# Linear layers 2 and 3 of a graph network: stored float16 counts times two float16 table parts

**Profiler page.** The page is one execution under the profiler, slowest core; times in us unless marked ns, Lnnn a source line. Parts: engine busy times, 40 slices in busy tenths (PEclk is TensorE's granted clock), DMA queues, the critical chain, the costliest instruction groups (busy, mean ns, idle before and its releaser), DMA issues.

```text
span 3302.9 us, 219046 instructions
## 1 busy us (share of the span) xinstructions
PE 2918.4 (88%) x88775; PEld 2722.9 (82%) x88775; DVE 2503.1 (76%) x4764; ACT 2057.0 (62%) x3886; POOL 703.6 (21%) x909
## 2 busy tenths in 40 slices
PE   3666665799999998799999997799999899999999
PEld 3555454699989997699989996699999799999999
DVE  8999999777767776677777775689899855565555
ACT  1433333677767776777767774677777555555555
POOL 2222123400011117200011116244444300000000
PEclk7777776999999999899999998799999999999999
DMA  3000000566656762466667663155555488868888
GB/s 74 7 6 6 6 6 20 179 186 182 189 167 185 190 183 68 142 186 187 185 171 188 185 182 56 50 180 183 182 183 184 147 262 265 265 214 246 272 262 252
DMA packets 409174, 518.87 MB, mean 157 GB/s; under 512 B 157279, under 2 KB 280709, under 8 KB 409095
## 3 DMA queue, kind: packets, MB, share of 16 engines
q1 hardware_dynamic: 395757, 498.98, 51.0%
q0 software_dynamic: 4000, 8.20, 2.2%
q10 hardware_dynamic: 9338, 10.73, 1.1%
HBM read 408.98 MB, written 108.72 MB: 157 GB/s over the span
## 4 chain that ended last, share of the span: by engine, by line
PE 70%; DVE 13%; issue 7%; DMA 4%; POOL 3%; ACT 2%; SPq 0%; DVEq 0%; POOLq 0%; ACTq 0%
PE psum L1349 19%; PE psum L1583 17%; PE psum L1367 9%; PE psum L1353 9%; PE psum L1570 6%; PE psum L1550 3%; PE psum L703 1%; DMA tabf<-in_x 1%; PE psum L1558 1%; DMA cells_kept<-arena 1%; DVE Hf L943 1%; DVE Hf L1082 1%; DMA arena<-rows_far,ovcur 1%; DVE Hf L2144 1%; POOL arena L2057 1%
## 5 line engine op out<-in xcount | busy, mean ns | idle before, releaser
L1349 PE MATMUL psum<-tabf,arena 125*32 125x128 f16 x40256 | 1091.8, 220 | 27.9 <-DVE arena L1445 16.0
L1353 PE MATMUL psum<-arena 96*32 96x128 f16 x20928 | 1027.5, 221 | 7.4 <-issue 7.4
L1349 PEld LDWEIGHTS psum<-tabf,arena 125*32 125x32 f16 x40256 | 949.8, 98 | 91.4 <-issue 45.0
L1400 ACT ACTIVATE arena<-psum 128x512 f32<-128x512 f32 x1300 | 775.2, 596 | 340.4 <-PE psum L1353 339.5
L1353 PEld LDWEIGHTS psum<-arena 96*32 96x32 f16 x20928 | 690.5, 95 | 7.7 <-issue 7.7
L1583 PE MATMUL psum<-tabr,cellr 125*125 125x256 f32 x5000 | 623.4, 285 | 6.2 <-ACT cellr L1502 6.0
L1583 PEld LDWEIGHTS psum<-tabr,cellr 125*125 125x125 f32 x5000 | 606.4, 187 | 7.1 <-issue 7.1
L1367 PE MATMUL psum<-arena 128*32 128x129 f32 x10400 | 565.9, 277 | 1.4 <-issue 1.4
L1502 ACT CAST cellr<-arena 125x630 fp32r<-125x630 f16 x500 | 359.7, 720 | 267.4 <-PE psum L1583 255.8
L1502 DVE CAST cellr<-arena 125x630 fp32r<-125x630 f16 x500 | 244.0, 488 | 241.3 <-PE psum L1583 236.0
L1612 ACT CAST arena<-psum 125x500 f16<-125x500 f32 x625 | 356.6, 578 | 100.7 <-PE psum L1550 46.0
(11 more groups left out here) (313 smaller groups left out, 4444.9 us busy)
## 6 DMA issues: line engine op xcount, KB each, us to landing
arena<-cells_kept SPq DMA_DIRECT2D x500, 315.0 KB, 3.5
cells_kept<-arena SPq DMA_DIRECT2D x625, 126.0 KB
arena<-slots_turned_from SPq DMA_DIRECT2D x152, 384.0 KB
tabf<-slots_turned_from SPq DMA_DIRECT2D x150, 384.0 KB, 4.0
arena<-slots_turned_from SPq DMA_DIRECT2D x50, 512.0 KB
tabf<-slots_turned_from SPq DMA_DIRECT2D x50, 512.0 KB
arena<-slots_turned_to SPq DMA_DIRECT2D x152, 96.0 KB
tabf<-slots_turned_to SPq DMA_DIRECT2D x150, 96.0 KB, 4.3
```

The lines of the kernel that those rows point to most:

```text
L1349: pe.matmul(psCell[b][q:q + GW, g * D:(g + 1) * D], fr, rows, start=g == 0 and p == 0, stop=False, tile_position=(0, q), skip_group_check= ...
L1353: m = pe.matmul(psCell[b][q:q + GW, g * D:(g + 1) * D], toB[part][:, here + q:here + q + GW], cur[:, part, g, :], start=g == 0 and 4 * k + ...
L1400: act.activation(msgs[:, SLOT[pos], :, 0:D], psCell[SLOT[pos]].rearrange("p (c d) -> p c d", d=D), ACT.Relu).then_inc(f_msg, 1)
```

**Timings so far.**

| | before |
|---|---|
| time, median of three runs | 3340.25 us |
| span of the profiled execution | 3302.9 us |
| TensorE busy | 2918.4 us (88%) |
| VectorE busy | 2503.1 us (76%) |
| ScalarE busy | 2057.0 us (62%) |
| L1583, products of layers 2 and 3, x5000 | 623.4 us busy |
| L1502, widening, ScalarE x500 and VectorE x500 | 359.7 us and 244.0 us busy |
| L1570, products of layer 1, x2500 | 380.2 us busy |

**Computes.**

```python
h = relu(layernorm(x))
inv_deg = 1 / max(deg, 1)
for i in range(3):
    agg = segment_sum(h[src], dst, num_segments=n) * inv_deg
    h = agg @ Wl[i].T + bl[i] + h @ Wr[i].T
    if i < 2:
        h = relu(h)
x = x + h
```

**Patch.** Layers 2 and 3 no longer widen the counts. Their table, too, is held as two float16 parts, and TensorE reads the loaded counts where they land, in chunks of 25 with four buffers in place of chunks of 10 with five. The values of the table are kept in the range of float16 by a power of two for each layer, computed from bounds on the weights by GpSimd at the start of the first message layer; Wl is multiplied by it and the inverse degree divided by it. The far rows are stored and gathered as both float16 parts, and one float16 product of 256 columns replaces a float32 product of 128 columns.

```diff
-KEPT = 10
-KEPT_BUFFERS = 5
-UNIT = 5
-UNIT_RING = 4
-UNITS = 2 * NT // UNIT
+KEPT = 25
+KEPT_BUFFERS = 4
+CHUNKS = 2 * NT // KEPT
...
-        rows_dram = nc.dram_tensor("rows_of_h", [N, D], F32, kind="Internal").ap()
+        rows_dram = nc.dram_tensor("rows_of_h", [N, LP * D], F16, kind="Internal").ap()
...
-        ovrow = sb("ovrow", [128, D])
-        ovone = sb("ovone", [128, 2, 126])
+        ovrow = sb("ovrow", [128, LP * D], F16)
+        ovone = sb("ovone", [128, 2, 126], F16)
...
             def loads(i):
-                for c in range(UNITS // 2):
-                    for e in range(2):
-                        sp.wait_ge(l_cast[e], kept_chunk(i, l, c) + 1)
+                for c in range(CHUNKS):
+                    sp.wait_ge(l_chunk, kept_chunk(i, l, c) + 1)
                     sp.dma_start(kept[c % KEPT_BUFFERS], cells_dram[bass.ds(i, 1), :, c * KEPT * 126:(c + 1) * KEPT * 126]
...
-        def widen(eng, copy, i, l, q):
...
-                pe.matmul(psA[u][0:P, 0:D], ovone[:, u, 0:P], ovrow[:], start=False, stop=False, skip_group_check=True).then_inc(l_ovd[u], 1)
+                pe.matmul(psA[u][0:P, 0:LP * D], ovone[:, u, 0:P], ovrow[:], start=False, stop=False, skip_group_check=True).then_inc(l_ovd[u], 1)
...
-            def total_kept(i, q):
...
+            def total_kept(i, c):
+                rounds = CHUNKS // KEPT_BUFFERS
+                pe.wait_ge(l_load[c % KEPT_BUFFERS], i * (16 * rounds) + (16 * ((l - 1) * PAIRED * rounds + c // KEPT_BUFFERS + 1)))
+                u, first = divmod(c * KEPT, NT)
                 if first == 0:
                     pe.wait_ge(l_agg, i * 2 + (l * (NT + 1) + u + 2))
-                if first + UNIT == NT:
+                if first + KEPT == NT:
                     far_total(i, u)
-                for k in range(UNIT):
-                    m = pe.matmul(psA[u][0:P, 0:2 * D], cells_r[:, q % UNIT_RING, k, 0:P], TABR[:, first + k].rearrange("p c d -> p (c d)"),
+                for k in range(KEPT):
+                    m = pe.matmul(psA[u][0:P, 0:LP * D], kept[c % KEPT_BUFFERS][0:P, k * 126:k * 126 + P],
+                                  TABL[:, first + k].rearrange("p c d -> p (c d)"),
                                   start=first + k == 0, stop=first + k == NT - 1, skip_group_check=True)
-                m.then_inc(l_unit, 1)
+                m.then_inc(l_chunk, 1)
...
+        def linear_factors(pool):
...
+            for l in range(L1):
+                pool.tensor_scalar(wT[:, LIN_L + l, :], wT[:, LIN_L + l, :], reach[:, 5, l:l + 1], None, ALU.mult).then_inc(s_lin, 1)
...
-                    act.copy((TABR if l else TABL)[:, duo(q), 0, :], H[:, duo(q), :]).then_inc(m_hi, 1)
+                    act.copy(TABL[:, duo(q), 0, :], H[:, duo(q), :]).then_inc(m_hi, 1)
...
-                        act.wait_ge(p_rows, linear_at(l, q))
+                        act.wait_ge(s_tab, l * NB_LOOPS + q // PER + 1)
                         store_rows(act, q // PER)
```

More of the change, by code:

```diff
@@ L177, in build @@
         half = NT * ROW // 2
-        tab_at = (nc.sbuf_base + 31) // 32 * 32
         tabf = sb("tabf", [128, 2 * half])
-        tabr = nc.alloc_sbuf_tensor_at("tabr", [128, NT * 2 * D], F32R, offset=tab_at)
-        TABR = tabr[0:P, :].rearrange("p (t c d) -> p t c d", t=NT, c=2)
         TAB = tabf[0:P, :].bitcast(BF16).rearrange("p (n t c d) -> p n t c d", n=2, t=NT, c=PARTS)
@@ L215, in build @@
         degc = sb("degc", [P, NT])
[L216 to L220, removed]
+        invdeg = sb("invdeg", [P, NT])
+        invdegs = [sb(f"invdegs{l}", [P, NT + 1]) for l in range(L1)]
+        norms = sb("norms", [128, 2 * L1 + 2])
+        widest = sb("widest", [128, L1])
+        growing = sb("growing", [128, L1 + 3])
+        reach = sb("reach", [128, 8, L1])
+        reachi = sb("reachi", [128, 2, L1], I32)
         acc = sb("acc", [P, 2, D])
@@ L251, in build @@
         STAGE_WORDS = PB * 2 * D * 4 + 4 * 128
-        arena_at = (nc.sbuf_base + 31) // 32 * 32
         arena = sb("arena", [128, arena_words])
         kept_words = KEPT * 126 // 2
[L255 to L258, removed]
+        KEPT_AT = 4 * 128
+        assert KEPT_AT + KEPT_BUFFERS * kept_words <= arena_words and CHUNKS % KEPT_BUFFERS == 0
         def carver(memory, words):
@@ L278, in build @@
         carve = carver(tabf[:, 0:(NW + L0) * D], (NW + L0) * D)
-        squares = carve([128, 2 * L0 + 1, D])
+        squares = carve([128, 2 * L0, D])
         bias2 = carve([1, 2 * L0, D])
-        bounds = carve([128, L0 + 1, D])
-        bound, linear_bound = bounds[:, 0:L0], bounds[:, L0]
+        bound = carve([128, L0, D])
         raised = carve([128, L0, D])
@@ L334, in build @@
         curS2 = carve([128, 2 * NT, 2, 2], BF16)
-        kept = [arena[:, STAGE_WORDS + n * kept_words:STAGE_WORDS + (n + 1) * kept_words].bitcast(F16) for n in range(KEPT_BUFFERS)]
+        kept = [arena[:, KEPT_AT + n * kept_words:KEPT_AT + (n + 1) * kept_words].bitcast(F16) for n in range(KEPT_BUFFERS)]
         carve = carver(Hf, NT * D)
@@ L350, in build @@
         ovint = carve([128, RG, PAIRED], I32)
+        squares_lin = carve([128, 2 * L1, D])
+        bias2_lin = carve([1, 2, D])
         carve = carver(Hf, NT * D)
@@ L532, in build @@
         l_load = [sem(f"linear_counts_loaded{n}") for n in range(KEPT_BUFFERS)]
-        l_cast = [sem(f"linear_counts_widened_by_{e}") for e in ("scalar", "vector")]
-        l_unit = sem("linear_unit_summed")
+        l_chunk = sem("linear_chunk_summed")
+        s_norms = sem("linear_weights_squared_and_summed")
+        s_factor = sem("linear_factor_step")
+        s_mean = sem("linear_means_scaled")
         def rows_of_x(dram, sbuf):
@@ L773, in sort_pe @@
             overflow(m)
-            pe.wait_ge(s_square, 6)
+            pe.wait_ge(s_square, 5)
             pe.wait_ge(o_rkc, 2 * NT)
-            pe.matmul(bank[0][:, L0 * D:(L0 + 1) * D], ones[:], squares[:, 2 * L0, :], start=True, stop=True)
             for l in range(L0):
@@ L872, in sort_act @@
             act.wait_ge(s_bound, 1)
-            act.activation(bounds.rearrange("p l d -> p (l d)"), bank[0][:, 0:(L0 + 1) * D], ACT.Sqrt, bias=eps[:], scale=512.0).then_inc(s_root, 1)
+            act.activation(bound.rearrange("p l d -> p (l d)"), bank[0][:, 0:L0 * D], ACT.Sqrt, bias=eps[:], scale=512.0).then_inc(s_root, 1)
             for u in range(2):
@@ L1296, in cells_sp, with power_of_two @@
                     stack(0, slice(NT - 1, NT), 1 + tiles_before(kk, False) + NT - 1)
+        def linear_factors(pool):
+            step = Steps(pool, s_factor)
+            squared = reach[:, 0, :]
+            def power_of_two(to, at, raised, lifted):
+                a = step.did(pool.tensor_scalar(raised, at, 2.0 ** 23, None, ALU.mult))
+                hold(pool, "pool", s_factor, a)
+                a = step.did(pool.tensor_tensor(lifted, at, raised, ALU.add))
+                hold(pool, "pool", s_factor, a)
+                a = step.did(pool.tensor_tensor(to, lifted, raised, ALU.subtract))
+                hold(pool, "pool", s_factor, a)
+            hold(pool, "pool", s_norms, 5)
+            step.did(pool.tensor_scalar(growing[:, L1 + 1:L1 + 3], norms[:, 2 * L1:2 * L1 + 2], 4.0 * 3.0, None, ALU.mult))
+            step.did(pool.memset(growing[:, 0:1], 4.0 * D))
+            a = step.did(pool.tensor_tensor(reach[:, 1, 0:2], norms[:, 0:2], norms[:, L1:L1 + 2], ALU.add))
+            hold(pool, "pool", s_factor, a)
+            a = step.did(pool.tensor_scalar(reach[:, 2, 0:2], reach[:, 1, 0:2], 3.0, None, ALU.mult))
+            hold(pool, "pool", s_factor, a)
+            for l in range(1, L1):
+                a = step.did(pool.tensor_scalar(growing[:, l:l + 1], reach[:, 2, l - 1:l], growing[:, l - 1:l], growing[:, L1 + l:L1 + l + 1],
+                                                ALU.mult, ALU.add))
+                hold(pool, "pool", s_factor, a)
+            a = step.did(pool.tensor_tensor(reach[:, 3, :], growing[:, 0:L1], widest[:], ALU.mult))
+            hold(pool, "pool", s_factor, a)
+            a = step.did(pool.tensor_scalar(squared, reach[:, 3, :], EPS, None, ALU.add))
+            hold(pool, "pool", s_factor, a)
+            power_of_two(reach[:, 3, :], squared, reach[:, 1, :], reach[:, 2, :])
+            a = step.did(pool.tensor_scalar(reach[:, 4, :], reach[:, 3, :].bitcast(I32), -0.5, float((2 * (127 + TOP) + 127) << 22),
+                                            ALU.mult, ALU.add))
+            hold(pool, "pool", s_factor, a)
+            a = step.did(pool.tensor_copy(reachi[:, 0, :], reach[:, 4, :]))
+            hold(pool, "pool", s_factor, a)
+            power_of_two(reach[:, 5, :], reachi[:, 0, :].bitcast(F32), reach[:, 1, :], reach[:, 2, :])
+            a = step.did(pool.tensor_scalar(reach[:, 6, :], reach[:, 5, :].bitcast(I32), -1.0, float(254 << 23), ALU.mult, ALU.add))
+            hold(pool, "pool", s_factor, a)
+            pool.tensor_copy(reachi[:, 1, :], reach[:, 6, :]).then_inc(s_mean, 1)
```

(94 more changed lines are left out.)

**Effect.** The kernel needs nearly the same time, 0.44% less.

The kernel takes 3326.02 us (median of 5 runs, 3319.49 to 3331.13) against 3340.25 us: ratio 0.9956, 95% interval 0.9943 to 0.9968. It is 14 us faster, 0.4%, where 52 us had been forecast; the time lies outside the range of 3264 to 3316 us.

The account below looks back on a forecast made before the run. The prediction took TensorE to bound the kernel in layers 2 and 3. It summed 70 - 15 - 4 - 3 = 48 us of gain, rounded up to 52, for 3288 us, range 3264 to 3316.

Parts of the forecast that it names:

- pace of the products: Layers 2 and 3, TensorE: a tile goes from 6.20 to about 5.5 us with float16 products, 70 us saved over 100 tiles.
- gathers in the steady part: Layers 2 and 3: one far-row buffer exposes a gather wait once per pair of tiles, 50 times, costing 15 us.
- fronts of both layers: Start of layers 2 and 3: longer wait for the first far row, wanted after 25 products not 45, costing 4 us.
- stalls around the result stores: Deeper buffers may absorb stalls around the result stores; for this the gain was rounded up from 48 to 52 us.
- the second case: Gather wait per pair in layers 2 and 3: 0.5 to 0.8 us if fuller queues slow the gathers.
- The DMA queues might hold the loads at 263 GB/s: Layers 2 and 3 stay as long as before and the kernel ends slower, about 3348 us; chance of slower 0.03.
- The widening was not what TensorE waited for, so taking it away counts for nothing: Layers 2 and 3: widening on ScalarE and VectorE goes, but TensorE did not wait for it; nothing counted.
- The new arithmetic at the start costs 3 us: Early in the kernel: the arithmetic for the scale was put at 3 us of added time.

**Why the prediction was wrong.**

The direction was right and the size was not: 52 us were forecast and 14 us measured.

The main cause of the small gain is one buffer for the gathered far rows. TensorE's products of layers 2 and 3 became faster, but GpSimd starts the gather for the next pair of target tiles only when the second far product of the pair before has read that buffer, and the gather is back some 6 us later, while a tile now needs 5.6 us. With the rows moved on to a second buffer by ScalarE, and nothing else changed, no tile behind a layer's front waits, a tile takes 5.57 us, and the steady parts of the two layers take 534.9 us in place of 569.1: the wait cost 34 us, where 15 had been forecast. The fronts are 2.8 us longer in that kernel, so that layers 2 and 3 shrink from 643.8 to 612.3 us in the traces. It takes 3286.88 us, 0.9845 of the time before in place of 0.9956, or 37 us less; 31.5 us of that stand in the two layers, and the rest is not located.

The account, from the traces of the changed kernel and of the kernel before profiled a second time (first to last product of layers 2 and 3: 643.8 against 661.1 us):

| term | forecast, us | measured, us | how it is worked out |
|---|---|---|---|
| pace of the products | -70 | -63 | a tile 6.20 us before, 5.57 us without any wait, times 100 |
| gathers in the steady part | +15 | +34 | 48 tiles of layer 2 last 280.9 us, of layer 3 288.2 us, against 267.5 us at 5.57 |
| fronts of both layers | +4 | +13 | first product to second far product, 17.5 and 16.4 us, above the 8.3 us of full pace, less the 4.1 us lost before |
| stalls around the result stores | -4 | -3 | before, layer 3 was 315.3 us long against 312.0 of layer 2; the waits beside the stores after the change are counted under gathers |
| between the two layers | 0 | +2 | 33.8 us before, 35.4 us after |
| layers 2 and 3 | -55 | -17 | 643.8 against 661.1 us |

Of the 38 us by which layers 2 and 3 miss the forecast, 19 are the wait for the gathers, 9 the fronts and 7 the pace.

- *TensorE bounds these layers, and float16 takes each product from 0.120 to 0.109 us.* Right in kind: with the wait gone, 50 products and a far product take 5.57 us. The forecast of about 5.5 us was rounded down, which made 70 us of 63: four products in 0.44 us are 0.110 us each, and 51 of them 5.6 us. (The 0.38 us of a far row before is the length shown for two passes; of the tile's 6.20 us it took about 0.2.) The Trainium skill, "TensorE: Matmul & The Clock Gate", section "Back-to-back issue gap", gives N / 2.4 + 2.5 ns for an isolated product of N columns at full clock, and other figures for a sustained stream; as an estimate the first is 109 ns for 256 columns, and the trace of this stream agrees with it (5.57 us for 51 products).
- *The wait for the gather becomes exposed once per pair of tiles.* The mechanism was named, and it is the mechanism; the step that failed is its size, "I count 15 us", where it cost 34. The forecast had two cases, 0.1 us per pair with the gather landing as before and 0.5 to 0.8 us with a slower one, and the sum took 0.3 us, between them. Measured were 0.7 us per pair, 48 times: the second case. The landing went from 4.1 to 4.4 and 4.6 us in layers 2 and 3, and what the loop takes past the 5.6 us of a tile goes straight to TensorE. In layer 3 one such wait, of 2.3 us beside a result store, was followed by a tile of 7.3 us at a granted clock of 0.79.
- *The first far row of each layer costs 4 us more.* It cost 13. With the far product after 25 products and not 45 the waits were 4.7 and 4.8 us (0.2 and 0.5 before), already more than the 2 us per layer of the forecast, and the forecast left out what comes behind them: the clock. After the wait the granted clock was 0.65 and 0.79 in the next 8 to 9 us, and the second tile took 8.6 and 7.3 us in place of 5.6. With the far product moved back to the place after 45 products, the wait in layer 2 was 2.6 us and the tile after it 7.3 us.
- *The DMA queues might hold the loads at 263 GB/s.* They did not: with the wait for far rows gone the queues ran at 295 and 304 GB/s, near the 306 that had been worked out as a ceiling, with no wait for counts.
- *The widening was not what TensorE waited for, so taking it away counts for nothing.* The traces bear it out: TensorE had waited 6.0 us in all for widened counts, four times, 5.1 us of it at the fronts of the layers, where it now waits 4.3 us for the table.
- *The new arithmetic at the start costs 3 us.* The first message layer began at 630.3 us in place of 624.9. From the last one-hot of the sort to there it is 63.6 us against 61.0, so about 3 us; of the other 2.8 us, 1.6 stand in the last stretch of the sort, in which GpSimd now squares more of the linear weights (18.2 us against 16.7; that this is the cause is not shown), and 1.2 ahead of it. Outside layers 2 and 3 the changed trace is 7 us longer in all, but its message layers, 1405 us, lie within the spread of the changed kernel and three others that differ from it only in layers 2 and 3 (1401 to 1407 us), so that this part is not put down to the change.

Open: what sets the landing time of a gather. In layer 2 it was 4.1 us at 265 GB/s before, 4.4 at 281, 4.8 at 291 to 295 with the second buffer, which would fit the rate, but also 4.8 at 272 GB/s with loads in chunks of 10, and 4.1 at 277 GB/s with the far product ahead of a tile's last five products. The Trainium skill, "DMA: Bandwidth & Descriptors", section "Latency and other measured facts", says that a lighter load on HBM makes the fixed cost of a DMA smaller; the first three numbers agree, the other two show that the rate is not all of it.

**What to carry to other kernels.**

When the bounding engine gets faster, look for every loop through another engine whose time is fixed, and set its length beside the new period: here a gather that was back after 5.7 us fitted into 6.2 us with half a microsecond to spare, and no more into 5.6. A second buffer took the loop off the path even though the gather then landed later (4.8 us and not 4.4). Ask for the worst landing times and not the median, since each late one is paid in full. And a wait at the front of a stage costs more than its length where the clock falls behind it: here a tile of 7.3 to 8.6 us in place of 5.6.

**What the runs showed that was not expected.**

- Ten waits of TensorE for far rows, of 2.5 to 7.8 us, in the changed kernel and the three that vary it, were each followed by a tile of 7.0 to 8.6 us in place of 5.6; the granted clock behind the waits of 4.7 and 4.8 us was 0.65 and 0.79 over the next 8 to 9 us. After waits of up to 0.9 us in layer 2 the clock stayed at 1.00. In between both occurred: the next tile took 7.3 us after a wait of 2.28 us, but 5.6 us after one of 2.29 us with the far product moved back, and the full pace also held after one of 2.2 us before the change. So the length of the wait alone did not settle it. The Trainium skill, "TensorE: Matmul & The Clock Gate", section "What's actually happening", says that the clock follows how busy TensorE has been; the ten long waits agree.
- One profiled execution of the kernel before had a span of 3302.9 us, where its timed runs took 3340 us and a second profiled execution had a span of 3334.8 us; nearly all of the difference lies in the message layers, far from the change. Terms read inside one stage were safe from it; the difference of the two first spans, which made the change look 22 us slower, was not.
